# A graph network on one core: the input stage walked in one loop with the rank rounds of the sort

## The edit

The rounds and the tiles of the input stage now share one loop on ScalarE, VectorE and TensorE. After six rounds alone each iteration first does round `it + 9` and then the input stage's steps of iteration `it`; the last iterations have no round left. VectorE's normalization is gone: a one-column `shift` (minus mean times rstd) takes its place and relu reads x directly with that bias and scale. The order of steps within an iteration is altered (`rstd, stats, shift, moments` on VectorE; `hT, std, relu, table` on ScalarE). The rounds' small results move to the upper halves of two PSUM buffers, the rows of x are loaded ahead of four edge arrays, the wait for the first weight stands ahead of the rounds, and the store of h is walked ahead of the first step table. Unchanged helpers that were only moved up are cut.

```diff
--- before.py
+++ after.py
@@ -53,6 +53,7 @@
 
 
 LEAD = 3
+ROUNDS_AHEAD = 9
 
 
 def groups_in(l):
@@ -108,6 +109,24 @@
         for c in range(2):
             iteration(2 * i + c, i, c)
     for it in range(TILES - 5, TILES + 2):
+        iteration(it, it // 2, it % 2)
+
+
+def walk_rounds(eng, steps, do, round_of):
+
+
+    def iteration(it, i, c):
+        if not isinstance(it, int) or it + ROUNDS_AHEAD < TILES:
+            round_of(it + ROUNDS_AHEAD, (c + ROUNDS_AHEAD) % 2)
+        steps.iteration(eng, do, it, i, c)
+    for k in range(ROUNDS_AHEAD - LEAD):
+        round_of(k, k % 2)
+    for it in range(-LEAD, 4):
+        iteration(it, it // 2, it % 2)
+    with eng.Fori(2, (TILES - 2 - ROUNDS_AHEAD) // 2) as i:
+        for c in range(2):
+            iteration(2 * i + c, i, c)
+    for it in range((TILES - 2 - ROUNDS_AHEAD) // 2 * 2, TILES + 2):
         iteration(it, it // 2, it % 2)
 
 
@@ -366,8 +385,8 @@
 
 
 
-        IN = NodeStage("in", [("rstd", 2), ("norm", 2), ("stats", 3), ("moments", 3)],
-                       [("hT", 1), ("relu", 2), ("table", -1), ("std", 3)], [("prod", 0), ("hT", 2)], None)
+        IN = NodeStage("in", [("rstd", 2), ("stats", 3), ("shift", 2), ("moments", 3)],
+                       [("hT", 1), ("std", 3), ("relu", 2), ("table", -1)], [("prod", 0), ("hT", 2)], None)
 
         HOP = NodeStage("hop",
                       [("rstd", 1), ("stats", 2), ("shift", 1), ("moments", 2), ("resid", 3)],
@@ -431,14 +450,14 @@
                 sp.dma_start(to[rest:rest + 1, whole, 0:E - at], a[at:E].rearrange("(o e) -> o e", o=1)).then_inc(done, 16)
             sp.wait_ge(raw_pads, 5)
             chunk_rows(raw_i[:, 0], src, src_in)
-            for to, a in ((raw_i[:, 1], dst), (raw_i[:, 2], edge_type), (raw_w[:, 0], w0), (raw_w[:, 1], w1)):
-                chunk_rows(to, a, others_in)
             sp.wait_ge(psem("x_clear"), 1)
             for t in range(0, TILES, OUT_TILES):
                 whole = min(OUT_TILES, N // P - t)
                 sp.dma_start(acc[:, t:t + whole, :], x[t * P:(t + whole) * P, :].rearrange("(t p) d -> p t d", p=P)
                              ).then_inc(x_in, 16)
             sp.dma_start(acc[0:LAST_ROWS, TILES - 1, :], x[(TILES - 1) * P:N, :]).then_inc(x_in, 16)
+            for to, a in ((raw_i[:, 1], dst), (raw_i[:, 2], edge_type), (raw_w[:, 0], w0), (raw_w[:, 1], w1)):
+                chunk_rows(to, a, others_in)
             sp.wait_ge(others_in, 16 * 12)
             sp.dma_start(dstD.rearrange("(i p) e -> p i e", p=P), raw_i[:, 1]).then_inc(dst_copied, 16)
 
@@ -474,8 +493,8 @@
                 for q, row in enumerate((tile_row, slot_row, need_row, free_row)):
                     sp.dma_start(row[k], tileD[k][STEP_TILES * q:STEP_TILES * (q + 1), :].rearrange(
                         "(o a) b -> o (a b)", o=1)).then_inc(tile_in, 16)
+            walk_sp([("store", 2)], dict(store=put_h))
             step_tables(0)
-            walk_sp([("store", 2)], dict(store=put_h))
             step_tables(1)
 
 
@@ -593,19 +612,16 @@
             load_weights(0, L0_w)
             load_weights(1, L1_ws[0], L1_wn[0])
             act.wait_ge(psem("sort_start"), 1)
-            def body(k):
+            def round_of(k, b):
                 act.wait_ge(sort_counts, k + 1)
-                if not isinstance(k, int):
+                if not (isinstance(k, int) and k < 1):
                     act.wait_ge(sort_ranks, k)
-                nc.scalar.copy(in_block[:, 0:COL_BLOCKS], ps_h[:, 0:COL_BLOCKS]).then_inc(sort_blocks, 1)
+                nc.scalar.copy(in_block[:, 0:COL_BLOCKS], ps_h[:, D:D + COL_BLOCKS]).then_inc(sort_blocks, 1)
                 act.wait_ge(sort_totals, k + 1)
-                if not isinstance(k, int):
+                if not (isinstance(k, int) and k < 1):
                     act.wait_ge(sort_begins, k)
-                nc.scalar.activation(begin[:, ds(k + 1, 1)], ps_T[:, 0:1], ACT.Identity,
+                nc.scalar.activation(begin[:, ds(k + 1, 1)], ps_T[:, D:D + 1], ACT.Identity,
                                      bias=begin[:, ds(k, 1)]).then_inc(sort_begins, 1)
-            body(0)
-            with act.Fori(1, TILES) as k:
-                body(k)
 
             def std(S):
                 def do(t, i, b):
@@ -690,7 +706,14 @@
                         scale(g // LAP, g % LAP)
 
 
-            walk(act, IN.s, dict(hT=high(IN), relu=relu(IN, "norm", ny), table=support, std=std(IN)))
+            def relu_in(t, i, b):
+                act.wait_ge(IN.v.sem, IN.v.at("shift", t))
+                if not first(t):
+                    act.wait_ge(IN.t.sem, IN.t.at("hT", t - 2))
+                    act.wait_ge(IN.store[b], 16 * i)
+                nc.scalar.activation(wide(nh[b]), acc[:, ds(t, 1), :], ACT.Relu, bias=mv[:, b, 4:5],
+                                     scale=mv[:, b, 3:4]).then_inc(IN.s.sem, 1)
+            walk_rounds(act, IN.s, dict(hT=high(IN), relu=relu_in, table=support, std=std(IN)), round_of)
 
 
             def clear_slots(i, k):
@@ -1038,13 +1061,70 @@
             dve.sem_inc(psem("sort_start"), 1)
             mask(0, 0)
             mask(1, 1)
-            for k in range(2):
-                pick(k, k % 2)
-            with dve.Fori(1, (TILES - 1) // 2 - 1) as i:
-                pick(2 * i, 0)
-                pick(2 * i + 1, 1)
-            for k in range(TILES - 3, TILES):
-                pick(k, k % 2, more=k < TILES - 2)
...
+            def x_rows(t, b):
+                return acc[:, ds(t, 1), :].rearrange("p o d -> p (o d)")
+            def round_of(k, b):
+                pick(k, b, more=not isinstance(k, int) or k < TILES - 2)
+            in_steps = dict(stats=stats(IN, x_rows), moments=moments(IN), rstd=rstd(IN), shift=shift(IN))
+
+            def stats_of_loaded(t, i, b):
+                if isinstance(t, int) and t < 1:
+                    dve.wait_ge(x_in, 16 * (TILES // OUT_TILES + 1))
+                in_steps["stats"](t, i, b)
+            walk_rounds(dve, IN.v, {**in_steps, "stats": stats_of_loaded}, round_of)
             dve.wait_ge(sort_picks, 2 * TILES)
             dve.wait_ge(others_in, 16 * 12)
             cast(1)
@@ -1150,13 +1177,6 @@
                     nc.vector.tensor_tensor(tile(keep, t), ps_M[:, 0:1, 0:D], bias[:, l:l + 1, :], ALU.add
                                             ).then_inc(S.v.sem, 1)
                 return do
-
-
-            def x_rows(t, b):
-                return acc[:, ds(t, 1), :].rearrange("p o d -> p (o d)")
-            dve.wait_ge(x_in, 16 * (TILES // OUT_TILES + 1))
-            walk(dve, IN.v, dict(stats=stats(IN, x_rows), moments=moments(IN), rstd=rstd(IN),
-                                norm=norm(IN, x_rows, lambda b: ny[b][:, :], [(IN.s, "relu")])))
 
 
             dve.wait_ge(IN.s.sem, IN.s.at("table", TILES - 1))
@@ -1413,7 +1433,7 @@
                     pe.wait_ge(sort_blocks, k)
                 for i in range(COL_BLOCKS):
 
-                    ins = nc.tensor.matmul(ps_h[:, i:i + 1], masks[b][:, i * P:(i + 1) * P], ones_b[:, :],
+                    ins = nc.tensor.matmul(ps_h[:, D + i:D + i + 1], masks[b][:, i * P:(i + 1) * P], ones_b[:, :],
                                            start=True, stop=True)
                 ins.then_inc(sort_counts, 1)
                 if not (isinstance(k, int) and k < 2):
@@ -1437,17 +1457,10 @@
                 if not first:
                     pe.wait_ge(sort_begins, k)
                 for i in range(COL_BLOCKS):
-                    ins = nc.tensor.matmul(ps_T[:, 0:1], in_block[:, i:i + 1].to_broadcast([P, P]),
+                    ins = nc.tensor.matmul(ps_T[:, D:D + 1], in_block[:, i:i + 1].to_broadcast([P, P]),
                                            ones_b[:, :], start=(i == 0), stop=(i == COL_BLOCKS - 1))
                 ins.then_inc(sort_totals, 1)
             pe.wait_ge(psem("sort_start"), 1)
-            for k in range(2):
-                body(k, k % 2, k == 0)
-            with pe.Fori(1, TILES // 2) as i:
-                body(2 * i, 0, False)
-                body(2 * i + 1, 1, False)
-            body(TILES - 1, 0, False)
-
             def turn(S, after="relu"):
                 def do(t, i, b):
                     pe.wait_ge(S.s.sem, S.s.at(after, t))
@@ -1463,6 +1476,14 @@
                 return ins
 
 
+            def prod(t, i, b):
+                pe.wait_ge(IN.s.sem, IN.s.at("hT", t))
+                if not first(t):
+                    pe.wait_ge(IN.s.sem, IN.s.at("table", t - 2))
+                product(ps_M[:, b, 0:D], nhT[b], lambda k: W[0][:, 0, k, :]).then_inc(IN.t.sem, 1)
+            pe.wait_ge(weights_in[0], 16)
+            walk_rounds(pe, IN.t, dict(prod=prod, hT=turn(IN)),
+                        lambda k, b: body(k, b, isinstance(k, int) and k == 0))
             pe.wait_ge(sort_begins, TILES)
             pe.wait_ge(sort_picks, 2 * TILES)
             turn_cells(1, raw_f[:, 1])
@@ -1476,15 +1497,6 @@
             turn_cells(5, step_key)
```

(36 more changed lines are left out.)

## The computation

```python
h = jnp.maximum(_layernorm(x, axis=-1), 0.0)            # (x - mean) / sqrt(var + eps), then relu
x = x + _L0_gnn_ref(h, L0_gnn_weight, L0_gnn_hop_logits, src, dst, edge_weight)
#   L0: support = h @ weight ; h1 = spmm(support) ; h2 = spmm(h1)
#       relu(hop_w[0] * h1 + hop_w[1] * h2 + h)
h = jnp.maximum(_layernorm(x, axis=-1), 0.0)
x = x + _L1_gnn_ref(...)     # three GraphSAGE layers
h = jnp.maximum(_layernorm(x, axis=-1), 0.0)
x = x + _L2_gnn_ref(...)     # one convolution
h = jnp.maximum(_layernorm(x, axis=-1), 0.0)
x = x + _L3_gnn_ref(...)     # sixteen relations with gates
```

## Baseline

| what | value |
| --- | --- |
| median of three runs | 8900.38 us |
| profiled execution, its own time | 8899.81 us |
| its span | 8898.1 us |
| busy share PE, PEld, DVE, ACT, POOL | 64%, 47%, 52%, 24%, 60% |
| sort rounds: first begins, TensorE's last ends | about 14 us, 154.6 us |
| tables behind the sort, up to the first statistics of the input stage | to 184.18 us |
| input stage: first statistics to the first instruction behind it on VectorE | 184.18 to 275.95 us |
| one round: counts on PE (seven matmuls), product with `before` on PE | 0.33 us, 0.51 us |
| one tile of the input stage: bn_aggr, reciprocal on DVE (mean) | 182 ns, 164 ns |
| one tile: square root, relu, copy of the product on ACT (mean) | 295, 416, 356 ns |
| one tile: normalization on DVE (mean) | 413 ns |
| four matmuls of the product with the weight on PE | 1.12 us |
| granted clock of TensorE, 14 to 164, 164 to 190, 190 to 290 us | 0.98, 0.50, 0.97 |

### One profiled run, no edit

One profiled execution on the slowest core, in us unless ns is written; L12 is line 12 of the kernel. 1 busy time (PEld: TensorE's weight loads), 2 busy tenths in 40 slices (PEclk: granted clock), 3 DMA queues, 4 the chain that ended last, 5 costly groups with the idle time before them and its releaser, 6 DMA issues. The chain is left out here.

```text
span 8898.1 us, 121425 instructions
## 1 busy us (share of the span) xinstructions
PE 5705.9 (64%) x21657; PEld 4218.3 (47%) x21682; DVE 4604.9 (52%) x9301; ACT 2126.7 (24%) x5639; POOL 5355.6 (60%) x5953
## 2 busy tenths in 40 slices
PE   6666657856664555565565656555656599966655
PEld 4444446645453444454444544444444444444444
DVE  7656655666666455545555455554333333334444
ACT  2555544433333000010000100002000044433332
POOL 0577760057775777757777677775777600047776
PEclk9988879978877788888888888888777799987777
DMA  2222237653333333333333333332333344433333
GB/s 60 89 106 105 106 129 230 214 156 105 105 105 115 110 105 105 105 102 105 105 105 105 107 112 111 111 107 86 105 105 105 110 135 136 135 117 105 105 105 116
DMA packets 569600, 1019.55 MB, mean 115 GB/s; under 512 B 106357, under 2 KB 393772, under 8 KB 569508
## 3 DMA queue, kind: packets, MB, share of 16 engines
q0 software_dynamic: 263648, 723.34, 27.4%
q1 hardware_dynamic: 294676, 288.31, 10.0%
q10 hardware_dynamic: 11184, 6.83, 0.3%
HBM read 757.50 MB, written 260.58 MB: 114 GB/s over the span
## 5 line engine op out<-in xcount | busy, mean ns | idle before, releaser
L1562 PE MATMUL ps_sum<-ring,onehot 128*128 x11936 | 3751.0, 483 | 2562.6 <-SPq L452 1441.2
L1562 PEld LDWEIGHTS ps_sum<-ring,onehot 128*128 128x128 f32 x11936 | 2892.9, 249 | 3366.4 <-issue 2812.8
L891 POOL DMA_INDIRECT ring<-table,stage x3920 | 3711.2, 947 | 1254.7 <-issue 1158.6
L1264 DVE TENSOR_TENSOR acc<-acc,ps_sum 128x256 f32 x4208 | 1768.5, 420 | 2635.6 <-PE ps_sum L1562 2157.6
L863 POOL DMA_INDIRECT by_src<-ring,stage x784 | 760.9, 971 | 349.9 <-issue 237.5
L891 POOL DMA_INDIRECT ring<-rel_table,stage x784 | 741.3, 946 | 279.5 <-issue 274.0
L682 ACT COPY stage<-D_idx 128x8 int32 (+1 forms) x294 | 57.2, 197 | 2838.9 <-PE ps_sum L1562 2834.4
L1462 PE MATMUL ps_sum<-ring,nhT 128*128 128x512 f32 x1568 | 711.8, 597 | 0.6
L1509 PE MATMUL ps_sum<-acc,keep 128*128 x1664 | 510.0, 461 | 286.5 <-DVE keep L1177 285.6
L908 POOL COPY acc<-zeros 128x256 f32 (+1 forms) x245 | 99.7, 407 | 973.2 <-ACT nodes L785 707.3
L1167 DVE TENSOR_TENSOR onehot<-ps_M,D_key 128x1024 f32<-128x1024 f32 x520 | 632.5, 1217 | 6.6 <-issue 5.7
(11 more groups left out here) (193 smaller groups left out, 3574.5 us busy)
## 6 DMA issues: line engine op xcount, KB each, us to landing
ring<-by_src SPq DMA_DIRECT2D x98, 1056.0 KB, 5.3
rel_table<-onehot SPq DMA_DIRECT2D x392, 256.0 KB, 2.1
ring<-table,stage POOLq DMA_INDIRECT x3920
table<-keep SPq DMA_DIRECT2D x147, 128.0 KB, 1.7
by_src<-ring,stage POOLq DMA_INDIRECT x784, 2.4
ring<-rel_table,stage POOLq DMA_INDIRECT x784
acc<-in_x_dram SPq DMA_DIRECT2D x12, 896.0 KB
hD<-nodes SPq DMA_DIRECT2D x49, 128.0 KB, 1.7
```

The costliest lines, as they stand in the source:

```text
L891: nc.gpsimd.indirect_dma_start(out=ring[:, slot, 0:D], out_offset=None, in_=table, in_offset=bass.IndirectOffsetOnAxis(ap=stage[:, slot:sl ...
L1264: nc.vector.tensor_tensor(a, a, ps_sum[:, of:of + 1, :], ALU.add).then_inc(added, 1)
L1562: ins = nc.tensor.matmul(ps_sum[:, of:of + 1, :], onehot[:, GROUP * (k % 2) + j, :], ring[:, ds(slot, 1), 0:D], start=not (pairs and j % 2 ...
```

## Timing with the edit

The edit cost 1.7% of the run time.

The changed kernel takes 9045.94 us (median of four runs, 9045.04 to 9047.7) against 8900.05 us before on the same chip: a ratio of 1.0166, with a 95% interval of 1.0153 to 1.018. It is slower by 146 us.

The account below looks back on a forecast made before the run. The serial head ahead of the row stage was taken to bound the kernel: 17 + 10 + 292 + 10, in all 330 us against 235 before, about 95 us more, giving 9000 us, within 8960 to 9050.

Parts of the forecast that it names:

- the ring: Merged iteration: VectorE's pick, tile moments, ScalarE's square root and relu, TensorE's transposes, then next ranks run in turn, about 6.8 us.
- The turn of the ring: One merged round: pick 1.18 + 0.55 + 0.97, tile steps 0.9, square root and relu 0.7, TensorE 2.3, hand-overs 0.25: about 6.8 us.
- TensorE's leg: In a merged round, transposes, counts, `before` and next ranks on TensorE: about 2.3 us, hand-overs priced apart.
- a lower clock: TensorE's clock may drop in the gaps of the merged loop and add some time; no size given.
- The sum: Head's rounds and input stage: 17 + 10 + 292 + 10, in all 330 us against 235 before, about 95 us more.
- the merged rounds: Head of the kernel: 43 rounds sharing a loop with input-stage tiles, 292 us.
- waiting on x and the weight: Start of the head: waiting for the loads of x and the weight, 10 us.
- Six rounds alone: Head, ahead of the merged loop: six rounds without tiles, 17 us.
- The tiles left at the end: Head, after the merged rounds: a tail of input-stage tiles, about 10 us.
- The old rounds and tiles: Head before the change: rounds 143 us and input-stage tiles 92 us, 235 us together.
- The path behind the head: Stages after the serial head: all wait for it, so its loss or gain goes straight into the end.
- The rival that failed: Merged loop: engines run ahead of one another, a round costs 3.9 us, some 30 us less, 8870 us; chance of faster 0.07.

## Review

### Why the prediction held, and where its sum did not: a loop closed across three engines

**The main cause.** The slowdown of 146 us comes from the order of work inside a merged iteration. VectorE picked round k ahead of the tile's statistics; ScalarE's square root and relu needed these; TensorE's transposes needed the relu, and its ranks of round k + 1 stood behind the transposes. So the three engines took turns, and a round took 8.33 us. With VectorE's tile steps put ahead of the pick, and nothing else altered, a round took 3.99 us and the kernel went from 1.0166 to 0.9961 of the time before. With the rounds and the tiles walked one after the other again, and the rest of the change kept, it took 0.9998 (0.9989 to 1.0008).

**The direction and the path.** The prediction read the ring from the order of steps in the diff and priced one turn with the durations of the kernel before. It forecast 9000 us, within 8960 to 9050, and 9045.94 us were measured. The direction and the ring are what the runs show; two of its sizes were off, and they were off in opposite directions.

**The turn of the ring was mis-sized.** It was put at 6.8 us and measured 8.33. In one merged round of the changed kernel's trace VectorE's part took 3.4 us (3.6 foreseen), square root and relu 0.9 (0.7 foreseen, with the plain relu's 0.42 us where the relu that also normalizes takes 0.60), and TensorE's leg, from the transposes to the next pick, 4.0 us, where 2.3 and 0.25 for the hand-overs of the whole turn were foreseen. The leg had been priced with durations taken at a granted clock of 0.97 to 1.00; in its turns of waiting TensorE got 0.70. The prediction said that a lower clock could add some, but gave it no size. With six more matmuls, which nobody reads, put into TensorE's wait of each round, the granted clock was 0.99 and the round 6.99 us, near the 6.8 that was reckoned for the full clock. The difference, 1.34 us over 42 rounds, is 56 us; the head of that kernel ended 55.5 us earlier (383.3 us in place of 438.8). The Trainium skill, TensorE: Matmul & The Clock Gate, section "What's actually happening", says that the throttled state is the default and that activity releases it. The trace agrees: 0.70 with the waits left empty, 0.99 with them filled.

**The sum.** Start, rounds and tiles together were put at 95 us more than before and came out 164 us longer (the start 11.9 us, rounds and tiles 382.0 against 229.9). Of the 69 us between them the merged rounds hold 58 (349.8 us against the 292 foreseen), and 56 of these are the clock. The rest is small. Ten microseconds were put in for waiting on x and the weight; the first pick came 11.9 us later (18.92 to 30.84 us). Six rounds alone were put at 17 us and took 17.0. The tiles left at the end were put at 10 us and took 15.2. The old rounds and tiles were put at 235 us and took 229.9.

**The path behind the head, and luck.** The prediction let everything that the head of the kernel (all that stands ahead of the row stage) loses go straight into the end. The row stage began 162.9 us later (275.95 to 438.82 us), and the profiled run's span grew by 146.7 us. So 90% went through and some 16 us came back. Had the whole delay gone through, the kernel would have taken 8900.05 + 162.9 = 9063 us, above the range. That the time lies within it is in part luck: a head reckoned too short was partly made good by later stages that nobody had reckoned with.

**The rival that failed and its price.** If the engines ran ahead of one another, the prediction said, a round would cost 3.9 us and the kernel would gain 30 us. This order does not meet the condition. With the tile steps ahead of the pick a round cost 3.99 us, so the price of a round was right. The kernel then gained 8912.68 - 8878.24 = 34 us, but by the traces the row stage began only 20.5 us earlier (275.95 to 255.5 us); some 14 us came behind the head, so that the 30 us were met is again partly luck.

**Left open.** The 16 us come back bit by bit: the first gather of the later stages starts 158.7 us later than before (1833.3 to 1992.0 us), the last before the relations 148.1 us later (7086.7 to 7234.8), in stages whose code is the same. They do not look like slack that swallows a delay, since the stages behind the head were also shorter, by some 14 us, in the kernel with the tile steps ahead of the pick, whose head ended earlier. With the six more matmuls it was 17 us (head 107.3 us later, kernel 90.3 us longer). With the rounds and the tiles walked one after the other it was some 6 us (head 4.1 us later, kernel 1.7 us shorter). These figures set heads and times of two chips side by side and are rough. What in the change shortens those stages was not followed.

### What to carry to other kernels

When two walks are merged into one loop on engines that work in order, follow one iteration round all engines. Here VectorE waited for TensorE's ranks at the start of its iteration and fed ScalarE at the end of it, and TensorE needed ScalarE's result ahead of its next ranks. Then the loop closes and the legs add up, however empty each engine looks (the fullest, TensorE, was busy for 62% of the merged stretch). Here the cure was order alone: the short steps that feed another engine go ahead of the long work that waits for one. Price TensorE's leg of such a ring at the clock that it gets while waiting, not at the clock of the dense stretch where the durations were read.

### What the runs showed of the hardware

TensorE's granted clock was 1.00 in the rounds before the change, which followed one another closely, and 0.70 on average in the merged rounds, with waits of about 3 us in each; the same eleven matmuls took 2.46 us there in place of 1.38. Filling the waits with matmuls that nobody reads made the kernel faster by 9057.56 - 9002.99 = 54.6 us against a kernel on the same chip that had the waits empty (its wait for the weight was moved too, worth 4.7 us at the end of the head).

The relu with the normalization folded in, which reads its bias and its scale from a column each, takes 596 ns where the plain relu took 416. The Trainium skill, ScalarE: Activation LUTs, section "What ACT_TABLE_LOAD costs", puts each such operand of one value per partition at about 93 ns; two would be 186 ns, an estimate by that page. The trace agrees, with 180 ns.

Issuing one load of 256 KB kept ScalarE's instruction stream for 7.08 to 7.10 us in all five traces of kernels in which it fell together with the rows of x from another queue; in the kernel before, where the rows of x were issued later (from 11.20 us on), it took 4.04 us, in its one trace. What else was in flight differed too, so the cause is not shown.
